# Attention turns in another order on three engines, with the first expert tile's up and down layers in the last attention turn

**Profiler page.** The page is one execution under the profiler, slowest core; times in us unless marked ns, Lnnn a source line. Parts: engine busy times, 40 slices in busy tenths (PEclk is TensorE's granted clock), DMA queues, the critical chain, the costliest instruction groups (busy, mean ns, idle before and its releaser), DMA issues.

```text
span 421.6 us, 13163 instructions
## 1 busy us (share of the span) xinstructions
PE 347.2 (82%) x5180; PEld 301.6 (72%) x5180; DVE 333.3 (79%) x1160; ACT 219.2 (52%) x468; POOL 29.2 (7%) x62
## 2 busy tenths in 40 slices
PE   0874887987866866847999999999998998993996
PEld 0663666775755755647898898898997997983985
DVE  3748877887786218799979899989989899899570
ACT  1144547646563435635855755746746647643510
POOL 4110111120122013000000000000000000000000
PEclk9969999899999989859999999999999999997999
DMA  7125343000000000225004104105005005005000
GB/s 240 59 68 172 116 131 110 1 19 19 0 2 0 3 0 1 109 96 203 2 3 148 70 2 166 48 0 206 7 0 213 0 0 213 0 2 214 5 14 14
DMA packets 15029, 28.18 MB, mean 67 GB/s; under 512 B 4882, under 2 KB 13332, under 8 KB 13844
## 3 DMA queue, kind: packets, MB, share of 16 engines
q1 hardware_dynamic: 14996, 27.73, 18.9%
HBM read 26.54 MB, written 1.18 MB: 66 GB/s over the span
## 4 chain that ended last, share of the span: by engine, by line
DVE 41%; PE 35%; issue 13%; ACT 8%; DMA 1%; DVEq 1%; SPq 0%; ACTq 0%
PE wide L1181 9%; PE wide L1162 6%; DVE wt_hi L899 6%; PE bank L1024 4%; DVE pick L808 3%; DVE area L864 2%; DVE z_k L875 2%; DVE area L874 2%; PE bank L1162 2%; DVE side_i L834 2%; DVE smax L720 2%; PE bank L1105 2%; PE bank L1190 2%; DVE top_i L792 1%; DVE area L738 1%
## 5 line engine op out<-in xcount | busy, mean ns | idle before, releaser
L1190 PE MATMUL bank<-up_sb,area 128*128 128x256 f32 x256 | 57.2, 382 | 0.7 <-ACT area L581 0.7
L1190 PEld LDWEIGHTS bank<-up_sb,area 128*128 128x128 f32 x256 | 48.0, 190 | 7.0 <-ACT area L581 0.8
L1181 PEld LDWEIGHTS wide<-wt_hi,area 128*128 128x128 bf16 x1536 | 40.4, 96 | 13.0 <-DVE wt_hi L899 8.2
L1181 PE MATMUL wide<-wt_hi,area 128*128 128x32 bf16 x1536 | 41.2, 177 | 8.4 <-DVE wt_hi L899 8.4
L542 ACT ACTIVATE area<-wide 128x512 bf16<-128x512 f32 x72 | 41.0, 599 | 7.7 <-PE wide L1128 5.1
L864 DVE TENSOR_TENSOR area<-lo_hi_k,iota_row 128x2048 bf16<-128x2048 bf16 x32 | 38.8, 1220 | 1.3 <-issue 1.3
L1162 PE MATMUL wide<-area 128*128 128x32 bf16 x1152 | 31.7, 178 | 5.3 <-DVE area L849 5.3
L1162 PEld LDWEIGHTS wide<-area 128*128 128x128 bf16 x1152 | 30.4, 97 | 5.7 <-DVE area L849 5.6
L899 DVE TENSOR_TENSOR wt_hi<-pick_hi,wt_part 64x1024 bf16<-64x1024 bf16 (+1 forms) x54 | 33.8, 626 | 0.7
L460 ACT ACTIVATE area<-area 128x1024 f32<-128x1024 f32 x16 | 17.0, 1065 | 28.0 <-DVE area L724 28.0
L581 ACT ACTIVATE area<-wide 128x512 f32<-128x512 f32 x32 | 19.1, 598 | 20.6 <-PE wide L1181 19.8
(11 more groups left out here) (167 smaller groups left out, 717.2 us busy)
## 6 DMA issues: line engine op xcount, KB each, us to landing
area<-lo_scratch SPq DMA_DIRECT2D x8, 2048.0 KB, 7.3
up_sb<-up SPq DMA_DIRECT2D x1, 2048.0 KB, 9.3
x<-x SPq DMA_DIRECT2D x1, 1024.0 KB, 5.7
area<-x_t SPq DMA_DIRECT2D x8, 128.0 KB, 2.0
wup_sb<-w_up_t SPq DMA_DIRECT2D x1, 1024.0 KB, 5.0
down_sb<-down_t SPq DMA_DIRECT2D x1, 1024.0 KB, 4.9
out<-y_out SPq DMA_DIRECT2D x8, 128.0 KB, 7.1
area<-w_kv SPq DMA_DIRECT2D x1, 512.0 KB, 4.0
```

The lines of the kernel that those rows point to most:

```text
L1181: last = mm(bank[scatter_bank[q]][:, j * 2 * EC:(j + 1) * 2 * EC], pick_k[:, pair, :], wt_hi[:, part, pair, :], start=part == 0, stop=part ...
L1190: last = mm(bank[2][:, 0:D], wt_e[:, c, :], up_sb[:, c, :], start=c == 0, stop=c == EC - 1)
```

**Old kernel.**

- time, median of 3 runs (lowest to highest): 424.6 us (422.77 to 425.93)
- the profiled execution's own time: 423.27 us
- its span: 421.6 us
- mean granted TensorE clock: 0.96
- busy PE / PEld / DVE: 347.2 (82%) / 301.6 (72%) / 333.3 us (79%)
- busy ACT / POOL: 219.2 (52%) / 29.2 us (7%)
- chain that ended last, by engine: DVE 41%, PE 35%, issue 13%, ACT 8%, DMA 1%

**Task.**

```python
def _attn(q, k, v):
    s = einsum('bhqd,bhkd->bhqk', q, k) * SCALE
    return einsum('bhqk,bhkd->bhqd', softmax(s), v)
# attention: q from layernorm(x); main keys and 16 extra keys, each with its own softmax
q = _ln(x @ Wq + bq);  k = _ln(y_main @ Wk + bk);  k_dca = _ln(y_dca @ Wkv_dca ...)
x = x + tanh(g_xattn) * ((_attn(q, k, v) + _attn(q, k_dca, v_dca)) @ Wo + bo)
# experts, on layernorm(x)
h = silu(x @ W_up + b_up) @ W_down + b_down
sim = einsum('pbthn,hkpn->pbthk', h @ W_q, keys)          # 2 sides x 8 heads x 45 keys
scores, idx = top_k(sim, 8)                               # per side and head
sc, pk = top_k(all 64 sums of the two sides, 8)           # the 64 chosen experts of a token
z = silu(einsum(h, down_embed[indices]) * softmax(sc))
x = x + tanh(g_ffn) * einsum(z, up_embed[indices])
```

**Patch.** The order of calls in an attention turn is changed on ScalarE (`act`), VectorE (`dve`) and TensorE (`pe`). On TensorE scores of t+1 stand ahead of the projection of t-1, and the context of t comes last. On VectorE the two softmax shifts are adjacent, the context product sits in the Newton steps of the query/key norm, and the residual and its statistics follow at the end of the turn. The first expert tile's up layer moves to the head of the last turn, its down layer to the head of the closing turn, and its top-8 search ahead of the last tile's context product; the last projection moves into the first expert turn, and its residual into the middle of `top_experts(0)`. Some PSUM banks and waits change with it.

```diff
-        up_bank = lambda t: (5, 6) if at(t, 0) else (3, 4)
+        up_bank = lambda t: (1, 3) if at(t, 0) else (3, 4)
-        sim_bank = lambda t: (7, 0) if at(t, 0) else (0, 1)
-        xn1_bank = lambda t: 1 if at(t, B - 1) else 3
+        sim_bank = lambda t: (7, 1) if at(t, 0) else (0, 1)
+        xn1_bank = lambda t: 0 if at(t, B - 1) else 3
...
                                ACT.Copy).then_inc(s("xn1_t_ready"), 1)
 
             def attention(t):
-                if there(t):
-                    exps(t, 0)
                 if there(t + 1):
                     take_qk(t + 1)
+                if there(t):
+                    exps(t, 0)
+                if at(t, B):
+                    take_hp(0)
+                if there(t):
+                    exps(t, 1)
+                if there(t + 2):
+                    squares(t + 2)
+                if there(t):
+                    take_prob(t, 0)
                 if there(t - 1):
                     take_sums(t - 1)
-                if there(t):
-                    take_prob(t, 0)
-                    exps(t, 1)
-                if there(t + 2):
-                    squares(t + 2)
-                if there(t - 2):
-                    take_xn1(t - 2)
-                if there(t):
-                    take_prob(t, 1)
-                if there(t + 2):
-                    take_v(t + 2)
                 if at(t, B - 1):
                     silu_up(0, 0)
                     silu_up(0, 1)
-                if at(t, B):
-                    take_hp(0)
+                if there(t):
+                    take_prob(t, 1)
+                if there(t + 2):
+                    take_v(t + 2)
+                if there(t - 2):
+                    take_xn1(t - 2)
                 if there(t - 1) and not at(t, B):
                     norm_x1(t - 1)
 
...
                 dve.wait_ge(s("qk_sq_ready"), t + 1)
                 dve.tensor_reduce(qk_ss[:, :], qk_sq[:, :, :], X, ALU.add).then_inc(s("qk_ss_ready"), 1)
                 dve.wait_ge(s("qk_ss_ready"), t + 1)
-                link(dve.tensor_scalar(qk_var[:, :], qk_ss[:, :], 1.0 / HD, EPS_QK, ALU.mult, ALU.add), lambda: meanwhile(0))
+                link(dve.tensor_scalar(qk_var[:, :], qk_ss[:, :], 1.0 / HD, EPS_QK, ALU.mult, ALU.add))
                 link(dve.tensor_scalar(qk_bits[:, :], qk_var[:, :].bitcast(i32), 1, None, ALU.arith_shift_right))
-                link(dve.tensor_scalar(root[:, :].bitcast(i32), qk_bits[:, :], -1.0, float(0x5F3759DF), ALU.mult, ALU.add), lambda: meanwhile(1))
+                link(dve.tensor_scalar(root[:, :].bitcast(i32), qk_bits[:, :], -1.0, float(0x5F3759DF), ALU.mult, ALU.add), meanwhile)
                 for i in range(3):
                     link(dve.scalar_tensor_tensor(root_sq[:, :], root[:, :], -0.5, root[:, :], ALU.mult, ALU.mult))
-                    if i == 0:
-                        meanwhile(2)
                     link(dve.tensor_tensor(root_err[:, :], root_sq[:, :], qk_var[:, :], ALU.mult))
                     link(dve.scalar_tensor_tensor(root[:, :], root_err[:, :], 1.5, root[:, :], ALU.add, ALU.mult))
 
...
             def attention(t):
                 if there(t):
                     softmax_shift(t, 0)
+                if there(t):
+                    softmax_shift(t, 1)
+                if there(t + 2):
+                    bias_qk(t + 2)
                 if there(t - 1):
                     invert_sums(t - 1)
-                if there(t):
-                    softmax_shift(t, 1)
-                if there(t - 1):
-                    take_context(t - 1)
-                if there(t + 2):
-                    bias_qk(t + 2)
-                if there(t - 1):
-                    residual(t - 1)
-                if there(t + 2):
-                    var_qk(t + 2, lambda part: stats_x1(t - 1, part) if there(t - 1) else None)
+                if at(t, B):
+                    top_keys(0)
+                if there(t + 2):
+                    var_qk(t + 2, lambda: take_context(t - 1) if there(t - 1) else None)
                     norm_qk(t + 2)
                 elif there(t - 1):
-                    for part in range(3):
-                        if part:
-                            link(last_stats)
-                        last_stats = stats_x1(t - 1, part)
+                    take_context(t - 1)
+                if there(t - 1) and not at(t, B):
+                    residual(t - 1)
+                    all_stats(t - 1)
+                if at(t, B):
+                    dve.wait_ge(s("iota_ready"), 1)
+                    top_experts(0, last_residual)
+
+            def last_residual():
+                residual(B - 1)
+                all_stats(B - 1)
+
+            def all_stats(t):
+                for part in range(3):
+                    if part:
+                        link(last_stats)
+                    last_stats = stats_x1(t, part)
 
             def top_keys(t):
 
...
                 mask_hi(0)
 
             steps(dve, attention, 2, chain, behind=1)
-            top_keys(0)
-            dve.wait_ge(s("iota_ready"), 1)
-            top_experts(0)
             steps(dve, experts, 2, chain, first=-1)
 
 
...
                 pe.wait_ge(s("xn1_ready"), t + 1)
                 pe.wait_ge(s("q_t_ready"), min(t + 4, B) if isinstance(t, int) else t + 4)
                 if at(t, B - 1):
-                    pe.wait_ge(s("hp_ready"), 2)
+                    pe.wait_ge(s("x1_done"), B)
+                if at(t, B - 3):
+                    pe.wait_ge(s("h_t_ready"), 2)
                 for g in range(G):
                     last = transpose(bank[xn1_bank(t)][:, g * P:(g + 1) * P], xn1[:, g * P:(g + 1) * P])
                 last.then_inc(s("xn1_t_ps"), 1)
...
             def attention(t):
                 if there(t + 2):
                     queries_keys(t + 2)
-                if there(t - 1):
-                    spread_sums(t - 1)
-                if there(t):
-                    turn_prob(t, 0)
-                if there(t - 1):
-                    project(t - 1)
-                if there(t - 2):
-                    turn_xn1(t - 2)
-                if there(t + 2):
-                    values(t + 2)
-                if there(t):
-                    turn_prob(t, 1)
-                if there(t + 1):
-                    scores(t + 1)
-                if there(t):
-                    context(t)
-                if at(t, -2):
-                    fold_keys()
-                if there(t + 2):
-                    turn_qk(t + 2)
                 if at(t, B - 1):
                     layer_up(0)
                 if at(t, B):
                     layer_down(0)
+                if there(t):
+                    turn_prob(t, 0)
+                if there(t - 1):
+                    spread_sums(t - 1)
+                if there(t):
+                    turn_prob(t, 1)
+                if at(t, -2):
+                    fold_keys()
+                if there(t + 1):
+                    scores(t + 1)
+                if there(t - 1) and not at(t, B):
+                    project(t - 1)
+                if there(t + 2):
+                    values(t + 2)
+                if there(t - 2) and not at(t, B):
+                    turn_xn1(t - 2)
+                if at(t, B):
                     similarities(0)
+                    turn_xn1(t - 2)
+                if there(t + 2):
+                    turn_qk(t + 2)
+                if there(t):
+                    context(t)
 
             pe.wait_ge(s("ident_ready"), 1)
             pe.wait_ge(s("wqk_ready"), 1)
...
             def layer_up(t):
                 if at(t, 0):
                     pe.wait_ge(s("ffn_in"), 64)
-                    pe.wait_ge(s("xn1_t_ready"), 1)
-                    pe.wait_ge(s("prob_t_ready"), G * B)
+                    pe.wait_ge(s("qk_ready"), B)
+                    pe.wait_ge(s("q_t_ready"), B)
+                    pe.wait_ge(s("xn1_t_ready"), B - 3)
                 if at(t, 1):
                     pe.wait_ge(s("xn1_t_ready"), B - 1)
                 reuse(pe, "z_got_ready", 4 * t - 5)
...
 
             def layer_down(t):
                 pe.wait_ge(s("h_t_ready"), 2 * (t + 1))
-                if at(t, 0):
-                    pe.wait_ge(s("qk_ready"), B)
                 reuse(pe, "by_k_ready", 4 * (t - 1))
                 reuse(pe, "y_ready", t - 2)
                 for c in range(NC):
...
 
             def similarities(t):
                 pe.wait_ge(s("hp_ready"), 2 * (t + 1))
-                if at(t, 0):
-                    pe.wait_ge(s("x1_done"), B)
                 if at(t, 1):
                     pe.wait_ge(s("xn1_t_ready"), B)
                 reuse(pe, "top_ready", t)
...
                     inner(t + 1, 0)
                     inner(t + 1, 1)
                 if at(t, -1):
+                    project(B - 1)
                     turn_xn1(B - 1)
                 if there(t + 2):
                     layer_down(t + 2)
```

(53 more changed lines are left out.)

**Forecast.** VectorE was taken to set the attention loop's pace. Turns +4.7 us and expert front -5.6 us sum to -0.9; half a microsecond was taken back for late token tiles, giving 424 us, range 418 to 431.

**Outcome.** New time over old: 1.0135, so slower.

The changed kernel takes 429.19 us (median of 3 runs, 427.92 to 432.01) against 424.6 us: the ratio is 1.0135, 95% interval 1.0093 to 1.0178, so it is slower by 1.35%. The profiled execution of the changed kernel took 427.92 us, its span is 426.2 us (4.6 us more than before), and its mean granted TensorE clock is 0.956 (0.96 before).

What follows compares the result with a forecast made beforehand.

Steps and rivals of the forecast that it cites:

- longer attention turns: Attention turns 0 to 6: +3.5 us for turns 1 to 5, -0.8 for turn 0, +2.0 for turn 6; sum +4.7 us.
- the moved expert front: Last turn's first maximum to second top-8 search: 38.4 us instead of 44.0, a gain of 5.6 us.
- The longer turn: Attention loop: one chain from softmax shifts to residual statistics takes about 15.2 us instead of 14.28; turns 1 to 5 +3.5.
- Turn 6: Attention turn 6: 14.3 us instead of 12.3, +2.0 us.
- That this chain alone sets the turn: Attention loop: the summed chain, softmax shifts through projection to residual and statistics, gives the turn's length, about 15.2 us.
- The first search: Last turn's first maximum to first top-8 search: 19.3 us instead of 28.1, with up-layer and SiLU inside the last turn.
- The step that failed: First to second top-8 search: about 19.1 us instead of 15.9, with deferred context, projection, residual and statistics between; later expert stage unchanged.
- The named way to the other side: Attention loop: tile loads miss the earlier bias by about 1.5 us in six turns, kernel 433 us; slower by over 1%: 0.28.

**Why the prediction was wrong.**

The forecast was 424 us, range 418 to 431, as the difference of two sums: +4.7 us for longer attention turns and -5.6 us for the moved expert front. Measured were 429.19 us: within the range, but a clear loss where a gain of half a microsecond was forecast. Stated outright, the kernel is slower because the new order of the attention turns costs about 6 us by itself (430.2 us with the order alone, against 424.3 for the kernel before), and because the moved expert front, which is worth 5.3 us, had 4.3 of them taken back by GpSimd's zero fill, which now lies over VectorE's index arithmetic. With the fill issued earlier and nothing else changed, the changed kernel took 424.9 us.

**The longer turn: the right chain, at too small a price.** The prediction summed one chain, softmax shifts, bias, reciprocal, spreading, transposes, scores, projection, residual and statistics, to 15.2 us. The trace shows that chain, at 15.50 us (15.21 us in the loop's last turn). Turns 1 to 5 cost 77.1 instead of 72.2 us, +4.9 where +3.5 was forecast, of which 1.0 us is a pause at the loop's head (0.3 us in each of three turns) that the sum had left out. Part of the 72.2 was a low clock, too: two of these turns ran at a mean granted clock of 0.94, and in the run of the kernel before with only its fill delayed, where all five had 1.00, they took 71.1 us. Held against that, the longer turns cost 6.0 us. Turn 6 cost +1.8 (forecast +2.0), and the last turn's first maximum came 5.2 us later (forecast +4.7).

**That this chain alone sets the turn: incomplete.** With the projection put back ahead of the scores a loop turn was still 15.27 us instead of 15.50, with the reciprocal ahead of the bias 15.08, with both 14.26 to 14.40 at the full clock. That fits a second chain, almost as long: from context, now last on TensorE, through the next queries and the bias to the reciprocal; with the projection put back, the bias waited 1.14 us for the queries. VectorE was busy for 12.1 us of the turn in the changed kernel and in the one with both (11.8 before), so its work is not what lengthened it. The 1.7 us that the prediction set down for the residual and the statistics at the end of the turn stand in the trace (120.54 to 122.28 us), but no run put them back alone, and with the other two pairs put round the turn was as short as before (14.28 us) with them still last.

**The first search: right.** From the last turn's first maximum to the first top-8 search 19.3 us were forecast in place of 28.1, and 18.66 were measured. Not all of the gain is the order: at a granted clock of 1.00 the kernel before, with only its fill delayed, took 26.46 us for this stretch, so about 1.6 of the 9.45 us go with the clock.

**The step that failed: that 19.1 us lie between the first and the second search, and that the rest of the expert stage is unchanged.** It was 20.87 us, and the first row mask then waited 2.24 us for its transfer, which before it had not. The sum counted the work moved behind the first search (the last tile's context product, projection, residual and statistics) rightly; it overlooked what hangs on the last statistics on another engine. GpSimd takes the last tile's inverse root from them and then, next in its program, fills the weight masks with zeros, for 5.22 us. Before, that fill began at 156.84 us, while VectorE waited for the first similarities and then ran the searches. Moved with the residual it began at 166.56 us, and a shift of the picked indices that otherwise takes 0.20 us took 4.71 us, until the fill ended. With the fill issued before the last inverse root, the distance from the first to the second search was 18.83 us, close to the 19.1 that had been summed. In the kernel before, the same fill delayed by one wait made the shift last 3.73 us and cost 3.0 us. Behind the first row mask the profiled changed kernel lost another 1.6 us (240.8 us to the end, before 239.3); kernels with a held shift took 239.6 to 241.5 us there, so its cause stays open.

The Trainium skill states the rule in its page SBUF — State Buffer, section Who interferes with whom: VectorE's copy, cast and tensor-scalar operations can, in their two-port modes, take the pair of SBUF ports that it shares with GpSimd, and whoever comes first holds the pair for its whole instruction. These traces agree: the shift ended within 0.05 us of the fill in all five kernels in which they met. Whether it ran in such a mode, no view shows.

**The named way to the other side** was that tile loads would come late for the earlier bias, 433 us. The changed trace does not show it: in the loop turn at 107.07 us the bias starts about as soon as the second softmax shift ends (112.36 us, 111.01 + 1.29 = 112.30), and no wait of the bias stands among VectorE's waits from 60 to 122 us.

**What to carry to other kernels.**

Before work is moved on one engine, list what other engines start on its results: a fill or copy that cost nothing in an idle stretch moves along and can land on a stretch that is full. When an order of calls makes a turn longer, look for a second chain nearly as long as the one that was found: here either undoing alone gave 0.2 to 0.4 us a turn of 15.5 and both gave 1.0 to 1.1. And before a stretch is compared between two kernels, compare its granted clock: 1.6 us of one apparent gain here went with the clock.

**What the runs showed of the hardware.**

- A VectorE operation that is held by GpSimd shows in the profile as a long operation, not as idle time: 4.71 us for a shift of 128 x 64 numbers that takes 0.20 us elsewhere. The view of VectorE's waits from 160 to 190 us does not name it; it is found by comparing the duration with that of the same line at another time.
- The same fill did not lengthen the top-8 searches, whose similarities lie in PSUM. In the kernel before it ran from 156.84 to 162.06 us, and the search that began at 159.28 us took 0.99 us for 8 operations, as it did in the changed kernel with no fill under it.
- The granted clock of the same calls differs between executions. From the last turn's first maximum to the first search the kernel before had a mean of 0.94, and with nothing but its fill delayed 1.00; the changed kernel had 1.00. With the new attention order alone it was 0.88 in 28.72 us. So the moved expert layers are not shown to be what raised it. The view by windows (window, its length, busy us of PE, PEld, DVE, ACT, POOL, granted clock, DMA share, GB/s), for the kernel before, then with its fill delayed, then after:

```profile
131.17:159.28 28.11, 20.84 (x235) 18.30 (x232) 10.61 (x21) 10.54 (x21) 5.30 (x7) 0.94 0.00 1
130.56:157.02 26.46, 19.19 (x235) 16.94 (x232) 10.61 (x21) 10.53 (x21) 2.93 (x6) 1.00 0.00 1
136.37:155.03 18.66, 16.28 (x195) 13.98 (x184) 8.81 (x17) 10.70 (x20) 2.88 (x6) 1.00 0.01 2
```
